# Key preparation of the second attention: 48-column key parts, split on GpSimd, turned in strips of 32 rows

## The chip, the core and the metric

One NeuronCore of a Trainium2 chip runs the whole program. The metric is the device time of one execution in microseconds; lower is better.

## What is computed

Two transformer layers over `x` (1024 tokens, 128 features) with one context of 6404 rows. Only the second cross attention matters for this change:

```python
def _L1_xattn_ref(q, k, v, Wq, bq, Wk, bk, Wv, bv, Wo, bo):
    H, D = (NUM_HEADS, HEAD_DIM)            # 16 heads of 8
    qh = (q @ Wq.T + bq).reshape(B, Nq, H, D).transpose(0, 2, 1, 3)
    kh = (k @ Wk.T + bk).reshape(B, Nkv, H, D).transpose(0, 2, 1, 3)
    vh = (v @ Wv.T + bv).reshape(B, Nkv, H, D).transpose(0, 2, 1, 3)
    scale = D ** (-0.5)
    attn = jax.nn.softmax(jnp.einsum('bhqd,bhkd->bhqk', qh, kh) * scale, axis=-1)
    out = jnp.einsum('bhqk,bhkd->bhqd', attn, vh)
    return out.transpose(0, 2, 1, 3).reshape(B, Nq, C) @ Wo.T + bo

x = x + _L0_xattn_ref(_layernorm(x), ctx_1024, ctx_1024, fside_1xSxS2_0, ...)
x = x + _L0_ffn_ref(_layernorm(x), ...)
x = x + _L1_xattn_ref(_layernorm(x), ctx_1024, ctx_1024, ...)
x = x + _L1_ffn_ref(_layernorm(x), ...)
```

`q` has 1024 rows, `k` and `v` are the 6404 context rows. All is float32.

## The kernel before

The program runs in five functions one after another: `cross_attention_0`, `moe_ffn_0`, `project_keys`, `cross_attention_1`, `moe_by_argmax`. Each gives every engine its own instruction list; the lists meet only at semaphores. `project_keys` is what changes.

**Scores with split numbers.** The second attention multiplies float32 queries and keys as bf16 parts: a number is the sum of a first, a second and a third bf16 part. A head of 8 features thus becomes a slot of 64 contraction rows that holds the part pairs that matter (six of them, 48 rows), rows for the softmax maximum (against ones) and zeros. Two heads make a pair of 128 rows. `kT` holds all keys in this form, [128, 8 pairs, 6404], bf16; `qn` the queries, not yet transposed.

**Chunks.** The context goes through in 13 chunks of 512 rows, four tiles of 128; the last has 260 rows. A chunk c is

- loaded (SyncE), turned by TensorE (`turn_chunk`) and copied to `p_chunkT` by ScalarE (`keep_chunk`);
- projected by TensorE, tile by tile, to keys and values (`project`, two passes per tile as it is float32); VectorE adds the bias to the keys, into `p_kf` (`keep_k`), ScalarE copies the values to `v_nat` (`keep_v`);
- split. ScalarE copies the first part three times into the slots of `p_kn` (`first_part`, L1132), GpSimd subtracts it (`leave`, L976, into the buffer `o_nat`), ScalarE copies the second part twice (`second_part`, L1151), GpSimd writes the third (`third`, L985). `p_kn` has 64 columns per head, of which those behind the parts were set once;
- turned by TensorE, two heads and one tile at a time, 32 transposes of 128 × 128 (`turn_keys`, L1044), into two PSUM banks in turn; a bank takes two pairs of heads over the four tiles, so a chunk fills four banks, b = 0 to 3. `keep` copies them to `kT`: ScalarE b = 0 and 2 (L1159), VectorE b = 1 and 3 (L1228);
- used: for the first unit of the attention, TensorE computes eight score pieces of 512 keys (`piece`, L1057), and VectorE takes the maximum of each (`reduce_piece`, L1213).

**Order.** A step works on several chunks. Step c, in the kernel before, has the pieces of chunk c − 1, the key transposes of chunk c, the split and projection of chunk c + 2 and the turn of chunk c + 3. On TensorE it is laid out by hand in 16 slices: a piece every second slice, the transposes in slices 0 to 7, the projection in 7 to 10, the chunk's turn in 12. Steps 1 to 8 are a hardware loop of four passes with two steps each. Each buffer (`p_kn`, `p_kf`, `p_chunk`, the pieces' banks) exists twice.

**Ahead of the steps** the layer norm of `x` runs (VectorE, with a Sqrt on ScalarE), the queries are projected (L1100), get their bias, are scaled by `tensor_scalar` (L1251) and split: VectorE does heads 0 to 3 (`split_queries`, L954 and L957), GpSimd the other twelve heads in three groups, beside chunks 11 and 12 and after them. `turn_first_queries` (L840) turns heads 0 and 1 of four tiles for the pieces; it stands ahead of step 0 on TensorE.

The attention itself (`cross_attention_1`) has, per slot, two products for the maxima (L1532) and two scores (L1517), which use 64 contraction rows each, and eight products of probabilities with values (L1550), whose 9 output rows go to PSUM partitions from 0, 32, 64 and 96.

## Time and profile before

| | us |
|---|---|
| three runs: 1558.14, 1553.84, 1554.79; median | 1554.79 |
| the profiled execution, its own time | 1555.71 |
| its span in the trace | 1553.9 |
| lies around the span | 1.8 |

Of the profile, the page gives the busy share of each engine over the whole span. PE is TensorE's matmuls, PEld its weight loads, DVE is VectorE, ACT ScalarE, POOL GpSimd. A row of the timeline has the start of a run of equal instructions, the time to the end of the last one, engine and line, what is written from what, how many, and in brackets how long the engine had been idle and what ended it. Rows by line give the count, then the busy time, the mean of one in ns, and the idle time ahead of them. Matmuls are pipelined: the time of one holds its way through the array, so that the distance between starts, not the length of one, is what a further one costs.

### The profile page before, as it was taken

What the parts mean: (1) busy time and instruction counts of PE and PEld (TensorE: products, weight loads), DVE (VectorE), ACT (ScalarE), POOL (GpSimd) and SP (SyncE); (2) the same over time, 40 slices, a digit from 0 to 9 for tenths busy, and PEclk for the clock granted to TensorE, in tenths of its full rate; (3) what the DMA queues carried; (4) which work ended last, traced back from release to release, by engine and by line L of the source; (5) the groups of instructions that cost most, each with busy time, mean ns of one, the idle gap of its engine ahead of it and who ended that gap; (6) DMA issues with size and microseconds to landing.
All of it is one profiled execution on the core that took longest, in us unless ns stands there. A gap on an engine that the chain in (4) does not pass through costs nothing. (4 is left out here: it accounts for less than half of the span.)

```text
span 1553.9 us, 31556 instructions
## 1 busy us (share of the span) xinstructions
PE 1421.9 (92%) x12549; PEld 611.4 (39%) x12549; DVE 1236.6 (80%) x1683; ACT 1074.0 (69%) x1888; POOL 80.9 (5%) x158
## 2 busy tenths in 40 slices
PE   7999999599756689999999999999999999999956
PEld 3667768344544422222222222322222222223224
DVE  5666565644657699999999999999999999998035
ACT  1312111222445459999999999999999999999931
POOL 0000000300122400000000000000000000000010
PEclk9999999699989979999999999999999999999976
DMA  7822400011000010000000000000000000000000
GB/s 243 281 85 89 165 0 1 27 35 47 26 22 24 0 21 1 2 2 1 1 2 1 1 1 2 1 1 1 1 2 1 2 1 2 2 2 1 2 1 14
DMA packets 31740, 43.51 MB, mean 28 GB/s; under 512 B 4469, under 2 KB 27834, under 8 KB 30714
## 3 DMA queue, kind: packets, MB, share of 16 engines
q1 hardware_dynamic: 31610, 41.69, 8.0%
q8 instruction: 92, 1.51, 0.4%
q14 instruction: 38, 0.31, 0.1%
HBM read 41.16 MB, written 0.52 MB: 27 GB/s over the span
## 5 line engine op out<-in xcount | busy, mean ns | idle before, releaser
L1616 ACT ACTIVATE x_probs<-banks 128x512 f32<-128x512 f32 (+1 forms) x1632 | 876.3, 630 | 30.1 <-PE banks L1517 24.6
L1658 DVE TENSOR_REDUCE x_cmax<-banks 128x2 f32<-128x986 f32 x780 | 859.4, 1176 | 11.4 <-PE banks L1532 9.9
L1550 PE MATMUL banks<-x_probs,v_nat 128*9 128x256 f32 x6464 | 511.4, 383 | 2.9 <-ACT x_probs L1616 0.9
L1517 PE MATMUL banks<-x_qb,kT 64*128 64x512 bf16 (+1 forms) x1632 | 323.9, 379 | 3.7 <-ACT x_probs L1616 3.7
L1532 PE MATMUL banks<-kT,x_qa 64*128 64x493 bf16 x1560 | 300.5, 382 | 6.0 <-DVE x_cmax L1658 5.3
L1532 PEld LDWEIGHTS banks<-kT,x_qa 64*128 64x128 bf16 x1560 | 75.1, 93 | 338.5 <-DVE x_cmax L1658 264.3
L1517 PEld LDWEIGHTS banks<-x_qb,kT 64*128 64x128 bf16 (+1 forms) x1632 | 144.1, 94 | 99.9 <-ACT x_probs L1616 45.2
L1550 PEld LDWEIGHTS banks<-x_probs,v_nat 128*9 128x9 f32 x6464 | 96.9, 88 | 206.5 <-issue 180.1
L496 ACT ACTIVATE a_pr<-a_ms,a_nmax 128x6404 f32<-128x6404 f32 x8 | 45.1, 5643 | 148.4 <-DVE a_nmax L393 148.4
L420 DVE COPY a_pT<-banks 128x512 f32<-128x512 f32 (+1 forms) x104 | 69.0, 670 | 57.7 <-PE banks L305 57.7
L326 PE MATMUL banks<-a_pT,a_ctx 128*128 128x128 f32 (+1 forms) x816 | 109.7, 278 | 4.7 <-DVE a_pT L420 4.7
L326 PEld LDWEIGHTS banks<-a_pT,a_ctx 128*128 128x128 f32 (+1 forms) x816 | 99.8, 191 | 7.7 <-DVE a_pT L420 4.5
L1213 DVE TENSOR_REDUCE cmax<-banks 128x512 f32 (+2 forms) x104 | 67.3, 668 | 40.9 <-PE banks L1057 40.2
L299 PE MATMUL banks<-a_kT,a_q_tile 128*128 128x512 f32 (+1 forms) x182 | 77.7, 580 | 0.9 <-DVE a_cmax L441 0.9
L388 DVE CUSTOM_DVE_ANT_0 a_ms<-banks,a_ms 128x512 f32<-128x512 f32 (+1 forms) x91 | 60.1, 670 | 17.4 <-PE banks L299 17.0
L1044 PE MATMUL banks<-identb,p_kn 128*128 128x128 bf16 (+1 forms) x408 | 36.2, 236 | 34.1 <-ACT kT L1159 34.1
L789 DVE TENSOR_TENSOR m_h<-m_silu,banks 128x512 f32<-128x512 f32 x34 | 23.4, 688 | 49.6 <-PE banks L637 48.0
L305 PE MATMUL banks<-ident,a_pr 128*128 128x128 f32 (+1 forms) x408 | 60.2, 273 | 0.0
L1057 PE MATMUL banks<-kT,qa 128*128 (+2 forms) x104 | 42.1, 412 | 12.3 <-DVE cmax L1213 12.2
L726 ACT ACTIVATE m_silu<-banks 128x512 f32<-128x512 f32 x34 | 20.3, 597 | 46.9 <-PE banks L634 46.9
L1641 DVE RECIPROCAL x_rtotal<-x_osum 128x8 f32<-128x8 f32 x16 | 3.1, 195 | 59.8 <-POOL x_osum L1479 59.8
L299 PEld LDWEIGHTS banks<-a_kT,a_q_tile 128*128 128x128 f32 x182 | 33.5, 190 | 41.1 <-issue 31.9
(235 smaller groups left out, 924.9 us busy)
## 6 DMA issues: line engine op xcount, KB each, us to landing
a_ms<-in_fside_1xSxS_dram SPq DMA_DIRECT2D x6, 3202.0 KB, 10.4
a_ms<-in_fside_1xSxS_dram SPq DMA_DIRECT2D x10, 512.0 KB, 4.4
a_chunk<-in_ctx_dram SPq DMA_DIRECT2D x12, 256.0 KB, 3.6
p_chunk<-in_ctx_dram SPq DMA_DIRECT2D x12, 256.0 KB, 2.8
a_ms<-in_fside_1xSxS_dram SPq DMA_DIRECT2D x1, 1154.0 KB, 7.9
m_w<-in_L_ffn_w_gate_dram SPq DMA_DIRECT2D x16, 64.0 KB, 1.8
m_w<-in_L_ffn_w_up_dram SPq DMA_DIRECT2D x16, 64.0 KB, 1.9
m_w<-in_L_ffn_w_down_dram SPq DMA_DIRECT2D x16, 64.0 KB, 1.9
```

The source lines that it names most:

```text
L299: pe.matmul(ps[c % SB][:, 0:n], q_tile[:, slot, :], kT[:, c * BANK:c * BANK + n], start=True, stop=True).then_inc(scores_ready, 1)
L305: mm = pe.transpose(ps[SB + gi % TB][0:rows, j * P:(j + 1) * P], pr[:, slot, kt * P:kt * P + rows], ident[:, :])
L326: mm = pe.matmul(ps[6 + slot][:, 0:P], ctx_nat[0:rows, kt, :], pT[0:rows, (gi - 1) % TB, j * P:(j + 1) * P], start=(kt == 0), stop=(kt == ...
L388: dve.tensor_tensor_reduce(ms[:, slot, at], ps[c % SB][:, 0:n], ms[:, slot, at], 1.0, LOWEST, ALU.add, ALU.max, cmax[:, slot, c:c + 1]).th ...
L420: cp = dve.tensor_copy(pT[:, gi % TB, 0:full * P], ps[SB + gi % TB][:, 0:full * P])
L496: nc.scalar.activation(pr[:, slot, :], ms[:, slot, :], ACT.Exp, bias=nmax[:, slot:slot + 1], accum_out=total[:, slot:slot + 1]).then_inc(p ...
L1213: nc.vector.tensor_reduce(cmax[:, r, bass.ds(c, 1)], ps[SBK + r % 2][:, 0:width(c)], AX_X, ALU.max).then_inc(piece_maxed, 1)
L1517: pe.matmul(bank[0:rows, :], kT[half, pair_of(u), kt * P:kt * P + rows], qb[half, u % 2, :], start=True, stop=True).then_inc(ring_ready, 1)
L1532: mm = pe.matmul(ps[M_BANK + 2 * (n % 2) + h][:, 0:PN], qa[half, u % 2, t * P:(t + 1) * P], kT[half, pair_of(u), k0:k0 + PN], start=True, ...
L1550: mm = pe.matmul(ps[ACC][at:at + HD + 1, first:first + n], vn[0:rows, kt, 2 * pair_of(u) + h, :], probs[0:rows, (u * KT + kt) % PB, h, fir ...
L1616: nc.scalar.activation(probs[0:rows, tile % PB, h, :], bank_of(item)[0:rows, :], ACT.Exp).then_inc(ring_done, 1)
L1658: nc.vector.tensor_reduce(cmax[:, u % 2, job // PIECES, job % PIECES, :], big[:, M_BANK + 2 * (n % 2):M_BANK + 2 * (n % 2) + 2, 0:PN], AX_ ...
```

## The change

`project_keys` is written anew in four respects.

**Layout of the parts.** `p_kn` has 48 columns per head: third part, ones and zeros, first, second, first part again, zeros. A slot of 64 rows comes out of it as two overlapping windows of 32 columns, from column 0 and from column 16. So each part is written once or twice, not up to three times. The queries' parts are put at other places to match (`Q_PARTS`), and the row for the maximum moves from 48 to 8.

**Transposes.** Each transpose takes one window: 32 output rows. Four of them, to PSUM partitions 0, 32, 64 and 96, do what one did: 128 per full chunk, 1,632 in all against 408.

**Who does what.** GpSimd splits the keys alone: two casts, a subtraction, a cast, a subtraction. ScalarE no longer has part copies; it copies banks 0, 1 and 2 to `kT`, VectorE bank 3. The scale goes into the query weights (ScalarE, at their copy) and the bias (GpSimd). VectorE splits only heads 0 and 1 of four tiles, and GpSimd the rest in five groups behind chunks 3 to 7.

**Order.** No hardware loop. A step s has the pieces of chunk s, the key transposes of s + 1, the projection of s + 3 and the turn of s + 4, in eight slots: one piece, 16 transposes, and in each second slot one tile's projection. Step −1 stands ahead of the wait for the split queries.

On TensorE, a steady step in the kernel before, from its first piece (`identb,p_kn` is a key transpose, `p_wT,p_chunkT` a projection, `kT,qa` a piece, `ident,p_chunk` the turn of a chunk):

```order
L1055 ISA
L1057 ISA
L1057 MATMUL banks<-kT,qa 128x512
L510 REGISTER_ALU
L1044 MATMUL banks<-identb,p_kn 128x128 x8
L1055 REGISTER_ALU
L1057 MATMUL banks<-kT,qa 128x512
L1044 MATMUL banks<-identb,p_kn 128x128 x8
L1055 REGISTER_ALU
L1057 MATMUL banks<-kT,qa 128x512
```

And in the changed kernel, step 0, with the turn of the first queries (`identb,q_nat`) ahead of its first piece:

```order
L841 MATMUL banks<-identb,q_nat 128x128 x4
L1038 MATMUL banks<-kT,qa 128x512
L1025 MATMUL banks<-identb,p_kn 32x128 x16
L1008 MATMUL banks<-p_wT,p_chunkT 128x256
L1038 MATMUL banks<-kT,qa 128x512
L1025 MATMUL banks<-identb,p_kn 32x128 x16
L1038 MATMUL banks<-kT,qa 128x512
L1025 MATMUL banks<-identb,p_kn 32x128 x16
L1008 MATMUL banks<-p_wT,p_chunkT 128x256
```

Eight transposes of full width between two pieces have become 16 narrow ones, they now stand behind every piece of a step instead of the first four, and each second time a tile's projection follows.

On ScalarE, one step in the loop of the kernel before:

```order
L1159 ACTIVATE kT<-banks 128x2x512
L1132 ACTIVATE p_kn<-p_kf 128x64x24
L1142 ISA
L1142 ACTIVATE v_nat<-banks 128x64x8
L1151 ACTIVATE p_kn<-o_nat 128x64x16
L1122 REGISTER_ALU
L1124 ACTIVATE p_chunkT<-banks 128x512
```

And a step of the changed kernel, with the head of the next:

```order
L1103 ACTIVATE kT<-banks 128x2x512 x3
L1090 ACTIVATE p_chunkT<-banks 128x512
L1095 ACTIVATE v_nat<-banks 128x64x8
L1103 ACTIVATE kT<-banks 128x2x512 x3
L1090 ACTIVATE p_chunkT<-banks 128x512
```

The two copies into `p_kn` are gone, and a third copy into `kT` has come.

The diff, cut to its core:

```diff
-K_PARTS = [(0, 0, 3), (1, 3, 2), (2, 5, 1)]
-Q_PARTS = [(0, (0, 3, 5)), (1, (1, 4)), (2, (2,))]
-MAX_ROW = 6 * HD
+K_ROWS = 6 * HD
+K_THIRD, K_FIRST, K_SECOND = 0, (2, 4), 3
+ONES_ROW = HD
+Q_PARTS = [(0, 2, 3), (4, 5), (6,)]
+MAX_ROW = HD
+SCALE_1 = float(HD) ** -0.5
...
-        kn = [sb(f"p_kn{i}", [P, GT * HEADS, SLOT], BF16) for i in range(2)]
+        kn = [sb(f"p_kn{i}", [P, GT * HEADS, K_ROWS], BF16) for i in range(2)]
...
+        FIRST = (slice(0, 2), slice(0, QT))
+        OTHERS = [(slice(2, 4), slice(0, QT)), (slice(0, HG), slice(QT, ST))] + [
+            (slice(h, h + HG), slice(0, ST)) for h in range(HG, HEADS, HG)]
 
         @block.gpsimd
         def _(pool):
...
+            def split_keys(c):
+                slot = c % 2
+                pool.wait_ge(k_kept, c + 1)
+                wait(pool, keys_turned, GROUPS * (c - 1))
...
+                for blk in K_FIRST:
+                    last = parts(lambda k, rest, to: nc.gpsimd.tensor_copy(to(blk), k))
+                    last.then_inc(pool_step, 1)
+                    link.n += 1
+                link.sync()
+                link(parts(lambda k, rest, to: nc.gpsimd.tensor_tensor(rest, k, to(K_FIRST[0]), ALU.subtract)))
+                link(parts(lambda k, rest, to: nc.gpsimd.tensor_copy(to(K_SECOND), rest)))
+                parts(lambda k, rest, to: nc.gpsimd.tensor_tensor(to(K_THIRD), rest, to(K_SECOND), ALU.subtract)
+                      ).then_inc(split_done, 1)
+
+            for c in range(CHUNKS):
+                split_keys(c)
+                if 3 <= c < 3 + len(OTHERS):
+                    split_queries(nc.gpsimd, link, *OTHERS[c - 3])
...
-                    if b == 0:
-                        pe.wait_ge(part2, c + 1)
-
-                    wait(pe, kT_kept[b % 2], GROUPS // 2 * c + b // 2)
+                    if b == 0:
+                        pe.wait_ge(split_done, c + 1)
+                    if b == 1:
+                        wait(pe, kT_kept[1], c)
+                    else:
+                        wait(pe, kT_kept[0], 3 * c + max(b - 1, 0))
                 for j, rows in enumerate(tiles_of(c)):
-                    h0 = j * HEADS + 2 * (2 * b + i)
-                    mm = pe.transpose(
-                        ps[KB + b % 2][:, :].bitcast(BF16)[:, i * BANK + j * P:i * BANK + j * P + rows],
-                        kn[slot][0:rows, h0:h0 + 2, :].rearrange("p h r -> p (h r)"), identb[0:rows, 0:rows])
+                    for w in range(4):
+                        head, first = j * HEADS + 2 * (2 * b + i) + w // 2, SLOT // 4 * (w % 2)
+                        mm = pe.transpose(
+                            ps[KB + b % 2][SLOT // 2 * w:SLOT // 2 * (w + 1), :].bitcast(BF16)[
+                                :, i * BANK + j * P:i * BANK + j * P + rows],
+                            kn[c % 2][0:rows, head, first:first + SLOT // 2], identb[0:rows, 0:rows])
...
+            def step(s):
+                for k in range(ROWS_0):
+                    if 0 <= s < CHUNKS:
+                        piece(s, k)
+                    if 0 <= s + 1 < CHUNKS:
+                        turn_keys(s + 1, k // 2, k % 2)
+                    if 0 <= s + 3 < CHUNKS and k % 2 == 0:
+                        project(s + 3, k // 2)
+                    if 0 <= s + 4 < CHUNKS and k == 5:
+                        turn_chunk(s + 4)
...
-            def first_part(c, slot):
...
-            def second_part(c, slot):
...
+            def step(s):
+                for b in range(GROUPS - 1):
+                    if 0 <= s + 1 < CHUNKS:
+                        keep(s + 1, b)
+                    if b == 2 and 0 <= s + 4 < CHUNKS:
+                        keep_chunk(s + 4)
+                if 0 <= s + 3 < CHUNKS:
+                    keep_v(s + 3)
+
+            act.wait_ge(w_turned, 1)
+            nc.scalar.activation(wT[:, 1:3, :], ps[7][:, D:3 * D].rearrange("p (j d) -> p j d", d=D), ACT.Copy)
+            nc.scalar.activation(wT[:, 0, :], ps[7][:, 0:D], ACT.Copy, scale=SCALE_1).then_inc(w_kept, 1)
+            keep_chunk(0)
...
-            nc.vector.tensor_scalar(xn[:, :, :], xn[:, :, :], float(HD) ** -0.5, None, ALU.mult).then_inc(q_scaled, 1)
...
-            split_queries(nc.vector, link, 0)
+            split_queries(nc.vector, link, *FIRST)
             dve.sem_inc(q_split, 1)
+            keep_k(2)
+            keep(0, 3)
...
+            for s in range(CHUNKS):
+                for r in range(ROWS_0):
+                    reduce_piece(s, r)
+                    if r == ROWS_0 - 2 and s + 3 < CHUNKS:
+                        keep_k(s + 3)
+                if s + 1 < CHUNKS:
+                    keep(s + 1, 3)
```

## Rows read from the trace of the kernel before

**Rows 1.** The page, part 1: busy us, share of the span, instructions.

```profile
PE 1421.9 (92%) x12549; PEld 611.4 (39%) x12549; DVE 1236.6 (80%) x1683; ACT 1074.0 (69%) x1888; POOL 80.9 (5%) x158
```

**Rows 2.** Stretches: length, busy PE, PEld, DVE, ACT, POOL (count), granted clock, DMA, GB/s.

```profile
401.40:424.90 23.50, 15.88 (x103) 13.69 (x104) 15.35 (x46) 11.65 (x14) 6.72 (x8) 0.85 0.12 34
424.90:438.60 13.70, 8.86 (x55) 6.36 (x53) 7.11 (x12) 5.98 (x7) 2.31 (x2) 0.75 0.07 20
...
480.90:491.20 10.30, 6.18 (x52) 4.50 (x52) 7.05 (x12) 5.58 (x7) 2.31 (x2) 1.00 0.08 25
491.20:551.70 60.50, 38.99 (x281) 23.24 (x281) 43.76 (x74) 26.66 (x34) 21.91 (x36) 0.89 0.03 7
```

**Rows 3.** Timeline of one steady step: start us, us, engine, line, instructions, idle before.

```profile
480.35 1.48 ACT L1132 ACTIVATE p_kn<-p_kf 128x1536 bf16<-128x1536 f32 x1 [2.96 <-DVE p_kf L1207]
...
483.36 1.06 ACT L1151 ACTIVATE p_kn<-o_nat 128x1024 bf16<-128x1024 f32 x1 [1.04 <-POOL o_nat L976]
...
484.80 1.02 ACT L1159 ACTIVATE kT<-banks 128x1024 bf16 x1
...
485.87 0.62 PE L1044 MATMUL banks<-identb,p_kn 128*128 128x128 bf16 x8 [3.19 <-ACT kT L1159]
...
487.70 1.03 PE L1030 MATMUL banks<-p_wT,p_chunkT 128*128 128x256 f32 x4
...
489.42 0.60 PE L1016 MATMUL banks<-ident,p_chunk 128*128 128x128 f32 x4
489.81 0.68 DVE L1207 TENSOR_TENSOR p_kf<-banks,p_bias 128x512 f32<-128x512 f32 x1
...
490.52 1.48 ACT L1132 ACTIVATE p_kn<-p_kf 128x1536 bf16<-128x1536 f32 x1 [2.88 <-DVE p_kf L1207]
```

**Rows 4.** Groups by line and form, 401.4 to 551.7: busy us, mean ns, idle before.

```profile
L1213 DVE TENSOR_REDUCE cmax<-banks 128x512 f32 x64 | 43.0, 688 | 30.6 <-PE banks L1057 30.0
...
L1159 ACT ACTIVATE kT<-banks 128x1024 bf16 x16 | 16.3, 1020 | 7.3 <-PE banks L1044 7.3
...
L1228 DVE COPY kT<-banks 128x1024 bf16 x16 | 10.9, 682 | 0.0
...
L1142 ACT ACTIVATE v_nat<-banks 128x512 f32 x8 | 4.6, 580 | 0.0
...
L1213 DVE TENSOR_REDUCE cmax<-banks 128x1 f32<-128x260 f32 x8 | 3.1, 424 | 0.6 <-PE banks L1057 0.6
```

**Rows 5.** The same for GpSimd alone, 398 to 553.

```profile
L976 POOL TENSOR_TENSOR o_nat<-p_kf,p_kn 128x512 f32<-128x512 f32 x12 | 13.9, 1155 | 79.2 <-ACT p_kn L1132 79.2
...
L954 POOL CAST q_nat<-p_xnT 128x256 bf16<-128x256 f32 x9 | 3.4, 399 | 0.4
L954 POOL CAST q_nat<-p_xn 128x256 bf16<-128x256 f32 x9 | 3.3, 398 | 0.1
L957 POOL TENSOR_TENSOR p_xnT<-p_xn,q_nat 128x256 f32<-128x256 f32 x3 | 2.0, 670 | 0.2
```

**Rows 6.** Timeline of TensorE in the attention, one slot at 700 us.

```profile
700.37 0.38 PE L1532 MATMUL banks<-kT,x_qa 64*128 64x493 bf16 x2
...
700.59 0.38 PE L1517 MATMUL banks<-x_qb,kT 64*128 64x512 bf16 x2
...
700.89 0.62 PE L1550 MATMUL banks<-x_probs,v_nat 128*9 128x256 f32 x8
```

**Rows 7.** Timeline ahead of the steps, 408 to 419 us.

```profile
408.31 0.69 DVE L1207 TENSOR_TENSOR p_kf<-banks,p_bias 128x512 f32<-128x512 f32 x1 [1.43 <-PE banks L1030]
...
412.80 1.89 PE L1030 MATMUL banks<-p_wT,p_chunkT 128*128 128x256 f32 x8
...
417.02 1.15 POOL L976 TENSOR_TENSOR o_nat<-p_kf,p_kn 128x512 f32<-128x512 f32 x1 [2.87 <-ACT p_kn L1132]
417.05 1.40 DVE L957 TENSOR_TENSOR p_xnT<-p_xnT,q_nat 128x256 f32<-128x256 f32 x1
...
418.89 0.40 PE L840 MATMUL banks<-identb,q_nat 128*128 128x128 bf16 x4 [4.20 <-DVEq L1256]
```

More of the change, by code:

```diff
@@ L926, in _ @@
             ctx_rows = a["ctx_1024"][0]
-            with sp.Fori(1, NCH // 2) as i:
-                for slot in range(2):
-                    sp.wait_ge(chunk_turned, 2 * i + slot - 1)
-                    ahead.load_chunk(sp, a, 2 * i + slot, slot)
+            for c in range(2, NCH):
+                sp.wait_ge(chunk_turned, c - 1)
+                ahead.load_chunk(sp, a, c, c % 2)
             sp.wait_ge(chunk_turned, NCH - 1)
-            sp.dma_start(chunk[:, 0, 0:LAST_TILES - 1, :],
+            sp.dma_start(chunk[:, NCH % 2, 0:LAST_TILES - 1, :],
@@ L946, in q_rows @@
+            sp.dma_start(chunk[0:KR, NCH % 2, LAST_TILES - 1, :], ctx_rows[KF * P:NK, :]
+                         ).then_inc(chunk_in[NCH % 2], 16)
+        def q_rows(heads, tiles, blk):
+            hg, h0 = heads.start // HG, heads.start % HG
+            rows = qn[:, hg * ST * HG:(hg + 1) * ST * HG, blk * HD:(blk + 1) * HD].rearrange(
                 "p (t h) d -> p t h d", h=HG)
-        def split_queries(eng, link, hg):
-            heads = slice(HG * hg, HG * hg + HG)
-            src = qf[:, :, heads, :]
-            rest = qleft[:, :, heads, :]
+            return rows[:, tiles, h0:h0 + heads.stop - heads.start, :]
@@ L980, in third @@
-            def third(c, slot):
-                wait_alone(pool, part1, c + 1, pool_passed)
-                wait_alone(pool, left_ready, c + 1, pool_passed)
-                for first, n, rows in put_rows(tiles_of(c)):
-                    hs = slice(first * HEADS, (first + n) * HEADS)
-                    ins = nc.gpsimd.tensor_tensor(kn[slot][0:rows, hs, 5 * HD:6 * HD], left[0:rows, slot, hs, :],
-                                                  kn[slot][0:rows, hs, 3 * HD:4 * HD], ALU.subtract)
-                ins.then_inc(part2, 1)
@@ L989, in step @@
[L989 to L1007 removed]
+                link(nc.gpsimd.memset(kn[i][:, :, ONES_ROW:ONES_ROW + HD], 0.0))
@@ L1198, in _, with keep_k @@
             link = Link(dve, dve_step)
-            def keep_k(c, slot):
+            def keep_k(c):
                 dve.wait_ge(kv_ready, c + 1)
-                wait(dve, left_ready, c - 1)
-                for first, n, rows in put_rows(tiles_of(c)):
-                    dst = kf[0:rows, slot, first * HEADS:(first + n) * HEADS, :].rearrange(
+                wait(dve, split_done, c - 1)
+                for first, n, rows in put_rows(c):
+                    dst = kf[0:rows, c % 2, first * HEADS:(first + n) * HEADS, :].rearrange(
                         "p (j h) d -> p j (h d)", h=HEADS)
```

245 lines of the change are left out of this document (74 added, 171 removed).

## The prediction

> **What bounds the kernel now.** I read the page first: TensorE, VectorE and ScalarE are all busy for most of the span, GpSimd hardly [rows 1]. These shares belong to the long second attention, which the change does not touch. So I cut the span into stretches [rows 2]: the stage that prepares keys runs from 401.4 to 551.7 us, 150.3 us in all: 23.5 us until the first score piece, one slow step of 13.7 us, then steps of some 10.3 us each. In such a step TensorE is busy 6.2 us, VectorE 7.1, ScalarE 5.6 and GpSimd 2.3: no engine is full, so a chain through several of them sets the period.
>
> The timeline of one step shows the chain [rows 3]. ScalarE copies the first key part (480.35, 1.48 us), GpSimd subtracts, ScalarE copies the second part (483.36, 1.06) and a chunk, and only then, at 484.80, a quarter of the transposed keys (1.02). TensorE, idle 3.19 us for that copy, goes on at 485.87, projects the chunk two steps ahead until 489.4, VectorE adds the bias at 489.81, and ScalarE starts the next first part at 490.52: 10.17 us after the last one. The copies on ScalarE stand in the path twice.
>
> **The change: ScalarE.** Both part copies go, a third key copy comes. Per chunk: 3 × 1.02 for keys, 0.58 for v, and as much for the equally large chunk, 4.2 us [rows 4]; before, 2 × 1.02 + 1.48 + 1.06 + 2 × 0.58 = 5.7. It is no longer in a loop with GpSimd: a key copy waits for transposes only. Hidden, if the period is over 4.5.
>
> **GpSimd.** Per chunk two subtractions of 1.155 us [rows 5] and three casts of 512 elements, which the trace lacks. 256-element casts take 0.40, the subtraction grows from 0.67 to 1.155 for twice the elements; lower bound 0.40, upper bound 1.155 (as a subtraction). I take 0.62, near the cast's own row, since it has one input. Sum 2.3 + 1.9 + 0.3 for the waits between = 4.5 us. The queries of four heads cost (3.3 + 3.4 + 2 × 2.0)/3 = 3.6 us (the second group of subtractions is as long as the one shown), behind chunks 5, 6 and 7: 8.1 us in those steps, 0.4 over the period below, 1.2 us in all. The split of a chunk starts when its bias add ends and is wanted a period later, a slack of some 3 us. It hides. If that cover goes, see the rivals.
>
> **VectorE.** 8 maxima × 0.688, one bias add 0.68, one key copy 0.68 instead of two [rows 4]: 6.9 us per step. All read PSUM, so I expect no clash with GpSimd in the steps.
>
> **TensorE.** A chunk had 32 transposes of 128 columns; it gets 128 of 32 output rows each, four for what one did; 1,224 more in the kernel. In the steady step eight old ones took 0.62 us from the first start to the last end with 0.22 for one, so (0.62 − 0.22)/7 = 0.057 us apart [rows 3]. Price of a new one: lower bound a quarter of that, 0.014, if four in the four column strips run side by side; upper bound 0.057, if they queue. The nearest row is the attention's product with 9 output rows, also in four strips [rows 6]: 8 of them, 256 columns f32, take 0.62 us, and one lasts 0.38, so the last starts 0.24 after the first. A 256-column f32 pass takes (1.03 − 0.38)/3 = 0.22 alone [rows 3]. Eight passes within 0.24 + 0.22 is two rounds of four side by side. I take 0.014: 16 transposes between two pieces cost 0.23 us. What the row does not show is the weight load: 9 columns there, 32 here.
>
> The Trainium skill speaks against that value. Its page TensorE: Matmul & The Clock Gate (section Wait — 56ns, not 53.3ns?) says that starts never come closer than about 25 ns; by it, an estimate, 128 transposes cost 3.2 us a chunk. The trace disagrees for strips, with the eight starts above. Its page TensorEngine Tiling (section Restrictions) says that column tiling switches the fast weight load off; no run here shows what that costs at 32 columns.
>
> The same rows give a price for going between full-width work and strips. From the last 512-column score pair (700.59) to the strips (700.89) are 0.30 us, of which 0.21 are its stream (the pair before it, 700.37 to 700.59, is 0.22 away); 0.09 us are left, with nothing waited for. The new step changes over twice between pieces: 0.18.
>
> Now the step, in eight slots of one score piece (0.21) and 16 transposes: a slot without projection 0.21 + 0.23 + 0.18 = 0.62; with a tile's projection (two passes, 0.43) or the chunk's turn (0.60 for four, so about 0.43 apart) 1.05. Five of 1.05, three of 0.62: 7.1 us of TensorE.
>
> A stall adds to it. Count from the end of slot 6, where the projection ends: 0.2 until its result, then on VectorE the bias add, the eighth maximum, the key copy and the next step's first maximum, 4 × 0.68: at 2.95 the third piece of the next step may start. TensorE comes to it sooner, even with its wait for the copy of v, which follows the bias add. From there slots 2 to 6 take 4 × 1.05 + 0.62 = 4.8. Period 2.95 + 4.8 = **7.7 us**, against 10.3.
>
> **Start.** Before, the first piece stands at 424.9 [rows 2], and the first transposes only at 419, since TensorE sat 4.20 us waiting for the query split on VectorE [rows 7]. Now the transposes of chunk 0 stand ahead of that wait. The second projection ends at about 414.7 as before; GpSimd has split chunk 0 by 413.5, since its bias add ended at 408.31 + 0.69 [rows 7]. The step then takes 5.0 us without pieces plus 0.4 of waits, then query turn and copy 1.0: first piece at 421.2. The query split itself is a quarter of the old one (2 heads × 4 tiles); alone about 1.5 us, but it meets GpSimd: VectorE's subtraction at 417.05 took 1.40 and ended 0.28 after GpSimd's of 417.02 [rows 7], so it waited for it. Eight operations with up to 1.1 us of wait each end between 417 and 421, still by then. The scale multiplication goes, which only shortens that path; the scaling of weights and bias is small and early; the Sqrt stands later on ScalarE by two weight copies and a chunk copy, about 1 us at most, which I cost at nothing as the projection hides it.
>
> **Sum.** Start 19.8 + ten steps × 7.7 + two steps without projections, bound by VectorE at 9 × 0.68 = 6.1, so 12.2 + the last eight half-width maxima 3.7 (3.1 busy, 0.6 idle [rows 4]) + 3.4 for one step at a lower clock (before, 13.7 against 10.3, at a granted clock of 0.75 on the mean, a mix of the 1.2 and the 2.4 GHz level [rows 2]) = 116.1 us, against 150.3. Gain 34.2. The profiled execution took 1555.7 against the median 1554.8, so the forecast is 1554.8 − 34 = **1521 us**. Unrolling removes register and branch instructions; before, no wait of the chain ends on one, so I give it nothing.
>
> **Rivals.**
> *Transposes two at a time* (the weight loads of 32 columns bound it; also about where the 25 ns rule lands). 64 × 0.057 = 3.6 us a chunk, slots 0.84 and 1.27. Period 2.95 + 4 × 1.27 + 0.84 = 8.9, the late steps 6.8, start 1.7 later: gain 19.5, **1535 us**. For it: loads longer than in the row. Against: the next load starts under a running matmul.
> *No overlap: slower.* Strips queue, at 0.057 each: 7.3 us a chunk, slots 1.30 and 1.73, period 12.5, late steps 10.4, start 5.3 later. 19.8 + 5.3 + 125 + 20.8 + 3.7 + 3.4 = 178, so 28 us more, **1582 us**. It decides where TensorE passes the old period: 0.038 us per transpose. Against it speak rows 6.
> *Changeovers cost nothing*: VectorE bounds at 6.9 us, no slow step: 19.8 + 69 + 12.2 + 3.7 = 105, **1509 us**.
> *GpSimd becomes the bound*: each cast 1.155, a chunk 6.1, the queries 8 × 0.67 = 5.4; 11.5 in three steps, 3.8 over the period each, less 1.5 of slack: 10 us lost, **1531 us**.
> *Not what it says*: if keys were not ready when wanted and the chain only moved, period 10: within 0.3% of before.
>
> **Chances.** Forecast 0.50, two at a time 0.18, GpSimd 0.08, free changeovers 0.08: faster by over 0.3% (4.7 us, about what a measurement of this kernel can tell from no change) 0.84. No difference 0.03. Slower 0.13. The range takes in all faster cases with the casts' and transposes' bounds around them: 1508 to 1542.
>
> **What would show it.** Piece to piece of the same number 7.7 us apart; 16 transposes between pieces in about 0.23 us between first and last start, their starts in fours; 0.09 idle at each changeover; GpSimd's five operations in 4.5 us; VectorE over 85% busy in the stage; the first piece near 421. A gap over 20 ns between each transpose and the next, or the stage ending after 530, would make it wrong.

## The result, and the profile after

The changed kernel takes 1521.92 us (median of 4 runs, 1519.82 to 1522.75) against 1556.47 us for the kernel before on the same chip (4 runs, 1553.84 to 1559.08): a ratio of 0.9777, 95% interval 0.9757 to 0.9796. That is faster by 34.6 us; 1521 was forecast.

The page's first part, of the profiled execution (span 1520.2 us):

```profile
PE 1427.0 (94%) x13733; PEld 603.8 (40%) x13773; DVE 1225.8 (81%) x1667; ACT 1058.1 (70%) x1876; POOL 109.5 (7%) x220
```

Against [rows 1] there are 1,184 more TensorE instructions recorded, for 5 us more of busy time. GpSimd does 29 us more and ScalarE 16 less. Nothing in this line says 34 us. The stretches do (length, busy PE, PEld, DVE, ACT, POOL with their counts, granted clock, DMA share, GB/s), from the stage's start at 400.0 us:

```profile
400.00:419.41 19.41, 14.64 (x199) 10.80 (x200) 14.08 (x42) 9.95 (x16) 12.52 (x19) 1.00 0.20 56
419.41:427.25 7.84, 7.23 (x145) 4.21 (x148) 5.22 (x8) 3.56 (x4) 2.93 (x3) 1.00 0.05 14
427.25:435.43 8.18, 7.34 (x153) 4.21 (x148) 6.48 (x11) 4.16 (x5) 5.89 (x13) 1.00 0.11 31
...
505.93:511.60 5.67, 4.84 (x110) 2.51 (x104) 5.67 (x10) 1.81 (x3) 0.00 (x0) 1.00 0.02 3
```

The first piece is ready to load its weights at 419.41, 19.4 us after the start. The next chunk's first piece stands at 427.25; from there seven steps are 8.18 long, and the last ones 8.22, 7.07, 6.13 and 5.67. The last maxima end at 515.6. The stage takes 115.6 us instead of 150.3 [rows 2]: 34.7 us less, the whole gain. In a steady step TensorE is now busy for 7.3 of 8.2 us, where it was busy for 6.2 of 10.3, and its granted clock is 1.00 in every row, where [rows 2] have 0.75 and 0.89.

One steady step on TensorE, from its first piece to its third (the record of the second, near 428.8, is missing) and on to the next step (start, us, engine, line, form, count, idle time before and its releaser). `kT,qa` is a piece, `p_kn` the key transposes, `p_wT,p_chunkT` a projection:

```profile
427.25 0.39 PE L1038 MATMUL banks<-kT,qa 128*128 128x512 bf16 x1
427.57 0.41 PE L1025 MATMUL banks<-identb,p_kn 128*32 128x128 bf16 x16
428.28 0.67 PE L1008 MATMUL banks<-p_wT,p_chunkT 128*128 128x256 f32 x2 [0.30 <-ACT v_nat L1095]
429.09 0.41 PE L1025 MATMUL banks<-identb,p_kn 128*32 128x128 bf16 x16
429.43 0.39 PE L1038 MATMUL banks<-kT,qa 128*128 128x512 bf16 x1
429.75 0.41 PE L1025 MATMUL banks<-identb,p_kn 128*32 128x128 bf16 x16
430.09 0.70 PE L1008 MATMUL banks<-p_wT,p_chunkT 128*128 128x256 f32 x2
430.63 0.38 PE L1038 MATMUL banks<-kT,qa 128*128 128x512 bf16 x1
...
432.47 0.38 PE L1038 MATMUL banks<-kT,qa 128*128 128x512 bf16 x1
...
435.44 0.39 PE L1038 MATMUL banks<-kT,qa 128*128 128x512 bf16 x1
```

Read the distances between starts, not the durations, since these overlap. Sixteen transposes last 0.41 us where one lasts 0.22 (next fence), so the last starts 0.19 after the first: 13 ns each. From a piece to its transposes are 0.32 us, of which the piece's stream takes 0.21; from there to the projection 0.34; from the projection to the next piece 0.54. The slot from 429.43 to 430.63 is 1.20 us long, where 1.05 was forecast, and the two from 430.63 to 432.47 take 1.84, where 0.62 and 1.05 were.

The only wait on another engine within the step is the one for the copy of v, 0.30 us. Step 0, the one of 7.84 us, has no such wait: its first projection (420.07) stands at its usual distance behind the transposes. So TensorE's own work fills 7.84 of the 8.18 us, and 0.34 are the delay by that wait. The third piece of a step (437.62 in the next one, by its weight load) stands at its usual 0.34 behind its transposes and waits for nothing, but not by much: VectorE ends the maximum that it needs at 437.47.

The groups by line and form, 401 to 520 us (busy us, mean ns of one, idle time before them), which answer to [rows 4] and [rows 5]:

```profile
L1161 DVE TENSOR_REDUCE cmax<-banks 128x1 f32<-128x512 f32 x96 | 63.9, 687 | 15.1 <-PE banks L1038 14.3 <-remote 0.8
L1025 PE MATMUL banks<-identb,p_kn 128*32 128x128 bf16 x1600 | 41.2, 222 | 8.1 <-issue 3.5 <-ACT qa L1132 1.7 <-DVE cmax L1161 0.6
L1103 ACT ACTIVATE kT<-banks 128x1024 bf16<-128x1024 bf16 x36 | 36.9, 1024 | 34.7 <-PE banks L1025 34.7
...
L974 POOL CAST p_kn<-p_kf 128x512 bf16<-128x512 f32 x24 | 14.0, 614 | 25.8 <-DVE p_kf L1147 25.6
L978 POOL TENSOR_TENSOR o_nat<-p_kf,p_kn 128x512 f32<-128x512 f32 x12 | 13.9, 1158 | 1.0
```

The cast on GpSimd that the trace of before did not have takes 0.614 us. GpSimd, ScalarE and VectorE all sit idle ahead of their work and wait for TensorE, or for what TensorE feeds: VectorE's 14.3 us are waits for pieces.

### The profile page after: what moved, and what is told of

The parts are those of the page before. It is cut to its first block and busy times, and to the rows that moved or that the text cites. A ratio compares the mean times of both kernels' runs of the same rounds, so it can differ in the third digit from the quotient of the medians.

```text
span 1520.2 us, 33554 instructions
## 1 busy us (share of the span) xinstructions
PE 1427.0 (94%) x13733; PEld 603.8 (40%) x13773; DVE 1225.8 (81%) x1667; ACT 1058.1 (70%) x1876; POOL 109.5 (7%) x220
## 5 line engine op out<-in xcount | busy, mean ns | idle before, releaser
L1161 DVE TENSOR_REDUCE cmax<-banks 128x1 f32<-128x512 f32 (+1 forms) x104 | 67.0, 667 | 15.2 <-PE banks L1038 14.3
L1400 POOL CAST q_nat<-x_nmax 128x8 bf16<-128x8 f32 x16 | 3.5, 221 | 871.5 <-DVE x_nmax L1594 859.6
L1103 ACT ACTIVATE kT<-banks 128x1024 bf16<-128x1024 bf16 (+1 forms) x39 | 38.7, 992 | 38.1 <-PE banks L1025 38.1
```

The lines of the kernel that those rows point to most:

```text
L1161: nc.vector.tensor_reduce(cmax[:, r, c:c + 1], ps[SBK + r % 2][:, 0:width(c)], AX_X, ALU.max).then_inc(piece_maxed, 1)
```

## The experiments

Each kernel is the changed one with one edit, except the one that starts from the kernel before. Ratios are to the kernel before.

**1. In what order the strips are filled.**

```diff
-                for j, rows in enumerate(tiles_of(c)):
-                    for w in range(4):
+                for w in range(4):
+                    for j, rows in enumerate(tiles_of(c)):
```

> The changed kernel, with the 16 transposes between two pieces ordered by strip (four tiles for PSUM partitions 0 to 31, then four for 32 to 63, and so on), where they went round the four strips. Theory (the transposes are cheap because neighbours go to different strips and run side by side): neighbours now queue in the same strip, up to 0.055 us each, a slot costs 0.4 to 0.6 us more, the period goes from 8.2 to 11 to 12.5 us, and the kernel takes 1555 to 1580 us. Rival (the array picks what it can run, or the weight loads set the pace anyway): no change, 1522 us.

Measured: 1531.00 us (1527.53 to 1532.73), ratio 0.9837 [0.9814, 0.9861], which neither the theory nor the rival had. The steady step of TensorE, then its last step:

```profile
452.50 0.44 PE L1025 MATMUL banks<-identb,p_kn 128*32 128x128 bf16 x16
452.87 0.39 PE L1038 MATMUL banks<-kT,qa 128*128 128x512 bf16 x1
...
508.48 1.34 PE L1025 MATMUL banks<-identb,p_kn 128*32 128x128 bf16 x12
```

Four transposes in a row into the same strip cost 0.44 us for sixteen instead of 0.41, and the period goes from 8.18 to 8.36 us: 2 us in the kernel. So the time of a group does not hang on neighbours going to different strips. The other 7 us come from one place that no theory had. The last chunk ends in a tile of 4 rows. In the change its transposes stand together at the end of a group, and twelve transposes take this long:

```profile
506.25 0.41 PE L1025 MATMUL banks<-identb,p_kn 128*32 128x128 bf16 x12
```

In strip order the 4-row tile comes once per strip, and the twelve take 1.34 us. That is six more changes between 128 rows and 4 for 0.93 us, 0.15 us each if all of it is put down to the changes; over eight groups 7.4 us, and the step is 12.77 instead of 5.67 us.

**2. How many strips.** In each slot only two strips, 0 and 1 or 2 and 3, for both halves of the pair; as many transposes as in the change.

```diff
-                    for w in range(4):
+                    for i, w in ((0, 2 * half), (0, 2 * half + 1), (1, 2 * half), (1, 2 * half + 1)):
```

> Each slot turns keys into two of the four column strips only (32-column strips 0 and 1 in even slots, 2 and 3 in odd ones, for both halves of the pair), with as many transposes as the change has. Theory (a narrow transpose costs about 14 ns to issue whichever strip it goes to): sixteen stay at 0.23 us, the period stays at 8.18 us, 1521 to 1523 us. Rival (transposes of different strips run beside each other, and the short time comes from four strips at work): sixteen into two strips take about twice 0.23 us, at least six slots a step pay 0.2 us more, the period goes to 9.4 us or more and the whole to about 1536 us.

Measured: 1538.35 us (1537.15 to 1538.82), ratio 0.9876 [0.9854, 0.9898]. TensorE in a steady step:

```profile
459.87 0.62 PE L1026 MATMUL banks<-identb,p_kn 128*32 128x128 bf16 x16
460.43 0.39 PE L1039 MATMUL banks<-kT,qa 128*128 128x512 bf16 x1
460.75 0.62 PE L1026 MATMUL banks<-identb,p_kn 128*32 128x128 bf16 x16
```

The rival holds: sixteen now take 0.62 us, so starts lie (0.62 − 0.22)/15 = 27 ns apart, with two strips at work, and 13 ns with four. In both, one strip takes a transpose every 51 to 53 ns, near the 57 ns of a full-width one [rows 3]. A narrow transpose is not cheap in itself; four strips take one each in the time of one full-width transpose. With experiment 1: what counts is how many each strip gets in a group, not in which order. The period was 9.59 us. Eight groups at 0.22 us more on top of TensorE's own 7.84 are 9.6; the wait for the copy of v no longer shows in the steady steps, since TensorE now comes to it later.

**3. How many changeovers.** The two groups of transposes of a bank stand together, in the odd slots; the projections stay in the even ones.

```diff
-                    if 0 <= s + 1 < CHUNKS:
-                        turn_keys(s + 1, k // 2, k % 2)
...
+                    if 0 <= s + 1 < CHUNKS and k % 2 == 1:
+                        turn_keys(s + 1, k // 2, 0)
+                        turn_keys(s + 1, k // 2, 1)
```

> The changed kernel, with 32 transposes in each second slot and the projection in the others: 8 changeovers a step, not 16. Theory (each changeover costs some 0.1 us and TensorE sets the period from the third to the seventh piece): 0.5 to 0.6 us for changeovers and 0.3 for weight loads go, the period falls from 8.2 to 7.1 us, near VectorE's 6.9, and the kernel takes 1509 to 1513 us. Rival (the period is VectorE's or ScalarE's): within 2 us of 1522; the copies to kT then come later in the step and may even lengthen it.

Measured: 1513.68 us (1511.19 to 1514.38), ratio 0.9731 [0.9712, 0.9749], an interval that lies apart from the change's; the period is 7.37 us, where 7.1 was expected. TensorE:

```profile
449.72 0.38 PE L1038 MATMUL banks<-kT,qa 128*128 128x512 bf16 x1
450.03 0.63 PE L1025 MATMUL banks<-identb,p_kn 128*32 128x128 bf16 x32
450.60 0.39 PE L1038 MATMUL banks<-kT,qa 128*128 128x512 bf16 x1
450.82 0.59 PE L1008 MATMUL banks<-p_wT,p_chunkT 128*128 128x256 f32 x2
451.25 0.38 PE L1038 MATMUL banks<-kT,qa 128*128 128x512 bf16 x1
```

The same 128 transposes per chunk, half as many groups. Two slots, one of each kind, take 1.53 us (449.72 to 451.25) instead of 1.84. What is gone from them is two changes between strips and full width and one place where a projection stands behind strips: 0.31 us for three, 0.10 each on the mean. The rows show the last one alone: behind a piece, a projection's two passes take 0.43 us to the next piece (450.82 to 451.25), as forecast. Behind strips they take 0.54 (430.09 to 430.63 above). So a projection pays 0.11 us for standing behind strips, beside the 0.11 of the changeover itself. The period gained 0.81 us and not all that the slots gave, since the stall part grew: TensorE now waits 0.57 us for the copy of v.

**4. The projection ahead of the transposes.** In a slot: piece, projection, transposes.

```diff
+                    if 0 <= s + 3 < CHUNKS and k % 2 == 0:
+                        project(s + 3, k // 2)
+                    if 0 <= s + 4 < CHUNKS and k == 5:
+                        turn_chunk(s + 4)
                     if 0 <= s + 1 < CHUNKS:
                         turn_keys(s + 1, k // 2, k % 2)
-                    if 0 <= s + 3 < CHUNKS and k % 2 == 0:
-                        project(s + 3, k // 2)
-                    if 0 <= s + 4 < CHUNKS and k == 5:
-                        turn_chunk(s + 4)
```

> The changed kernel, with a tile's projection and the chunk's turn right behind the piece and the narrow transposes after them. The number of changeovers between full width and strips stays at 16 a step, but the float32 weight load of a projection (0.19 us) can now run under the piece. Theory (each projection that follows strips shows some 0.1 us of its first weight load): three of them lie in the part of the period that TensorE sets, so 0.3 us less per step, 1518 to 1519 us. Rival (VectorE's chain or the wait for the copy of v sets the period): no change or up to 3 us more, since the transposes of slot 0 now queue behind the projection that waits for v.

Measured: 1518.50 us (1515.76 to 1520.25), ratio 0.9765 [0.9745, 0.9784], period 8.02 us.

```profile
452.68 0.39 PE L1038 MATMUL banks<-kT,qa 128*128 128x512 bf16 x1
452.90 0.59 PE L1008 MATMUL banks<-p_wT,p_chunkT 128*128 128x256 f32 x2
453.43 0.41 PE L1025 MATMUL banks<-identb,p_kn 128*32 128x128 bf16 x16
453.77 0.39 PE L1038 MATMUL banks<-kT,qa 128*128 128x512 bf16 x1
```

The slot is 1.09 us (452.68 to 453.77) instead of 1.20: the second 0.11 is gone, the two changeovers stay. The weight loads (PEld) show what is gone. In the changed kernel, where the projection's first matmul starts at 430.09:

```profile
430.09 0.30 PEld L1008 LDWEIGHTS banks<-p_wT,p_chunkT 128*128 128x128 f32 x2
```

and in this one, where it starts at 452.90:

```profile
452.68 0.41 PEld L1008 LDWEIGHTS banks<-p_wT,p_chunkT 128*128 128x128 f32 x2
```

Behind a piece, the projection's first load starts 0.22 us ahead of its matmul and lies under the piece. Behind strips it starts with its matmul, and nothing covers it.

The period gains only 0.16 us. Three slots gain 0.1 each (the fourth projection waits for the copy of v in any case) and the one with the chunk's turn 0.04; the first slot gives back 0.14, since the projection comes to that wait earlier and its transposes now stand behind it, and the small rest goes in the slots without projection. No piece of these steady steps waits for VectorE. The medians of this kernel and of the change are 3.4 us apart and the intervals of their ratios overlap, so the size rests on the traces.

**5. Does GpSimd bound?** One subtraction more per chunk, its result written over.

```diff
+                link(parts(lambda k, rest, to: nc.gpsimd.tensor_tensor(rest, k, to(K_FIRST[0]), ALU.subtract)))
```

> The changed kernel, with GpSimd's first subtraction of each chunk done twice (same inputs, same result): 1.16 us more of GpSimd per chunk, 5.8 in all against a period of 8.2. Theory (GpSimd hides): 1 us at the start, where the first transposes wait for it, and 0 to 2 us behind the three large query groups: 1523 to 1525 us. Rival (GpSimd is in the path of each step): 13 x 1.2 = 15 us more, 1537.

Measured: 1521.82 us (1519.33 to 1523.77), ratio 0.9773 [0.9751, 0.9795]: as the change. The period is 8.18 us but for one step of 9.10, behind the large query groups: there TensorE waits 1.19 us for GpSimd's third part. So GpSimd is hidden, with over a microsecond to spare in the steps without queries and less where they lie. The idle time in the change says so as well, on GpSimd's timeline in a step without queries:

```profile
487.98 1.16 POOL L980 TENSOR_TENSOR p_kn<-o_nat,p_kn 128x512 bf16<-128x512 f32 x1
493.04 1.17 POOL L974 CAST p_kn<-p_kf 128x512 bf16<-128x512 f32 x2 [3.90 <-DVE p_kf L1147]
```

**6. Does VectorE bound?** Key copies two and two, one more on VectorE and one less on ScalarE.

```diff
...
-                for b in range(GROUPS - 1):
+                for b in range(0, GROUPS, 2):
...
+                    if r == 4 and s + 1 < CHUNKS:
+                        keep(s + 1, 1)
```

> The changed kernel, with the four key copies of a chunk shared as before, two on ScalarE and two on VectorE (the added one behind the fifth maximum). VectorE has 7.5 us a step in place of 6.9. Theory (in the stretch from the third to the seventh piece VectorE waits for TensorE, 1.2 us a step): the copy fits in there for the most part, 0 to 3 us more, 1522 to 1525. Rival (VectorE bounds the step): 12 x 0.68 = 8 us more, 1530.

Measured: 1520.61 us (1519.46 to 1523.57), ratio 0.9770 [0.9749, 0.9792], period 8.18 us, late steps 6.57 and 5.82 instead of 6.13 and 5.67. So 0.68 us more on VectorE do nothing to the period, and 1.02 less on ScalarE neither. The clause of the change that gives ScalarE three copies of four is worth nothing that shows by itself.

**7. The wait for the queries in its old place**, ahead of step −1.

```diff
-            step(-1)
             pe.wait_ge(q_split, 1)
             turn_first_queries(pe, qn, identb, ps[SBK], qa_turned)
+            step(-1)
```

> The changed kernel, with the turn of the first queries, and so the wait for their split, ahead of step -1 on TensorE, as in the kernel before. Theory (about 5 us of the gain come from letting chunk 0's transposes pass that wait): step -1 starts near 416.5 in place of 410.7, the copies of the turned queries then hide, and the kernel takes 4 to 6 us more, 1526 to 1528. Rival (the start is bound by the chunks' chain): no change. If the idle time drops TensorE's clock, up to 3 us more on top.

Measured: 1527.67 us (1524.41 to 1529.12), ratio 0.9812 [0.9790, 0.9834]; the first piece at 425.5 us, 26.4 after the stage's start (399.2 here) against 19.4 in the change, and the period 8.18. TensorE ahead of it:

```profile
415.25 0.60 PE L841 MATMUL banks<-identb,q_nat 128*128 128x128 bf16 x4 [5.26 <-DVEq L1181]
415.78 0.62 PE L1025 MATMUL banks<-identb,p_kn 128*32 128x128 bf16 x16
416.33 1.22 PE L1008 MATMUL banks<-p_wT,p_chunkT 128*128 128x256 f32 x2
...
421.54 0.41 PE L1025 MATMUL banks<-identb,p_kn 128*32 128x128 bf16 x16
```

This is the wait of [rows 7] again, now 5.26 us. And the step behind it runs slowly at first: the same sixteen transposes take 0.62 and later 0.41, two passes of a projection 1.22 and in a steady step 0.70. TensorE has fallen to the lower clock in its idle time. The order is worth 6 us by the medians and 7 by the first piece, part of it by not idling.

**8. The kernel before with its loops written out**, for what unrolling does alone.

```diff
-            with pe.Fori(0, (LOOP_TO - LOOP_FROM) // 2) as i:
+            for i in range((LOOP_TO - LOOP_FROM) // 2):
```

and the same on the other engines.

> The kernel before, its hardware loops in the key stage written out, nothing else changed. Theory (the chain over ScalarE and GpSimd sets the period of 10.2 us, and no register or branch instruction lies in it): within 2 us of the kernel before. Rival (the loop's register instructions and branches cost time): 3 to 8 us faster.

Measured: 1563.01 us (1555.88 to 1569.00, 12 runs), ratio 1.0043 [1.0027, 1.0060]: 0.4% slower than with loops, which neither the theory nor the rival had. The stretches, in the form of [rows 2]:

```profile
452.40:462.20 9.80, 6.07 (x52) 4.51 (x52) 6.95 (x12) 5.44 (x7) 2.31 (x2) 1.00 0.10 27
462.20:474.70 12.50, 9.04 (x52) 6.54 (x52) 7.09 (x12) 5.46 (x7) 2.31 (x2) 0.73 0.07 21
```

and TensorE in the second of them:

```profile
463.15 0.61 PE L1044 MATMUL banks<-identb,p_kn 128*128 128x128 bf16 x8
...
466.82 1.04 PE L1044 MATMUL banks<-identb,p_kn 128*128 128x128 bf16 x8 [2.85 <-ACT kT L1159]
```

A step at full clock takes 9.8 us where the loops had 10.17 to 10.3, so unrolling gives some 0.4 us a step. But in other steps the clock falls in the idle time ahead of the key copy, and eight transposes take 1.04 us instead of 0.61. Four steps of 11.1 to 12.5 us eat the gain and more. The idle time alone does not decide it: a wait of 2.85 us stands in the steps of 9.8 us too, and one of 3.19 in the steady step of [rows 3], with a granted clock of 1.00. Unrolling is no part of the 34 us by itself; what it is worth together with the rest of the change was not run.

**9. Is it the narrow layout?** Keys in 64 columns and full-width transposes, with all else of the change: the parts that the 48 columns spare are two more casts per chunk on GpSimd.

```diff
-K_ROWS = 6 * HD
-K_THIRD, K_FIRST, K_SECOND = 0, (2, 4), 3
+K_ROWS = 8 * HD
+K_THIRD, K_FIRST, K_SECOND = 0, (2, 4, 6), (3, 5)
...
-                    for w in range(4):
...
+                    h0 = j * HEADS + 2 * (2 * b + i)
...
```

> The changed kernel, with keys of 64 columns per head (first part three times, second twice, as its two windows laid one behind the other) and one full-width transpose where four narrow ones were: 32 per chunk, no changeovers. GpSimd gets two casts more per chunk, 5.7 us in place of 4.5. Theory (strips cost what their changeovers cost): TensorE has 5.4 us a step, VectorE bounds it at 6.9 to 7.0; GpSimd, with the queries 9.3 us in three steps, gives some 5 us back: 1513 to 1518 us. Rival (TensorE's time does not matter): 1522 us or more by GpSimd.

Measured: 1514.88 us (1511.13 to 1517.45), ratio 0.9739 [0.9718, 0.9760]: no slower than the narrow layout, but some 6 us faster ((0.9777 − 0.9739) × 1556), with intervals that just touch; its stage is 6.4 us shorter in the traces. The period is 6.85 us, but three steps take 10.97, 7.64 and 9.29 us. A steady and the longest step, then TensorE in the longest:

```profile
444.30:451.20 6.90, 5.92 (x53) 4.33 (x52) 6.29 (x11) 4.16 (x5) 6.47 (x13) 1.00 0.13 37
451.20:462.20 11.00, 7.77 (x55) 5.39 (x52) 6.57 (x11) 4.16 (x5) 10.36 (x18) 0.84 0.09 24
```

```profile
454.73 0.49 PE L1028 MATMUL banks<-identb,p_kn 128*128 128x128 bf16 x4 [3.23 <-POOL p_kn L984]
```

Four full-width transposes do what sixteen narrow ones do, without a changeover. GpSimd is busy for 10.36 of 11.0 us there, and the clock dips in the 3.23 us for which TensorE waits for it. The narrow layout buys GpSimd two casts a chunk, which this kernel needs only where query splits lie, and pays for them in changeovers in every slot. With half the changeovers (experiment 3) the narrow layout is no slower than this one: 1513.68 us against 1514.88, and a stage of 107.6 us against 109.6, from its first instruction to the last maxima. So the loss lies in the many changes and in the projections behind strips, not in the strips themselves.

**10. The same with the queries spread**, the three large groups cut in halves behind six chunks.

```diff
-            (slice(h, h + HG), slice(0, ST)) for h in range(HG, HEADS, HG)]
+            (slice(h, h + 2), slice(0, ST)) for h in range(HG, HEADS, 2)]
...
```

> The full-width key preparation, with the three large groups of query splits cut in halves that lie behind chunks 5 to 10 instead of 5, 6 and 7. Theory (with full-width keys VectorE sets a period of 6.85 us, and the three long steps of 10.97, 7.64 and 9.29 us come from GpSimd's queries): GpSimd has 5.3 + 2.0 = 7.3 us of work on six chunks, no step is over 7.6 us, and about 5 us of the 7.4 us excess go: 1509 to 1511 us. Rival (the long steps are something else, such as GpSimd and VectorE hindering each other): as many microseconds are lost in other steps, 1514 to 1515 us.

Measured: 1516.26 us (1512.13 to 1517.48), ratio 0.9728 [0.9705, 0.9751]: no better. The long steps are now 8.18, 9.84 and 7.88 us. GpSimd, 440 to 520 us:

```profile
L974 POOL CAST p_kn<-p_kf 128x512 bf16<-128x512 f32 x21 | 12.1, 616 | 0.5
...
L940 POOL CAST q_nat<-p_xnT 128x128 bf16<-128x128 f32 x19 | 5.2, 293 | 0.8
```

It hardly idles. It had no slack to spread into, and halves cost more: two casts of 128 elements take 0.59 us, one of 256 elements 0.40 [rows 5]. The forecast bound of 7.3 us a step was too low: on GpSimd's timeline a chunk's split and half a group of queries take 8.18 us (448.65 to 456.83), of which the half has 2.8, not 2.0, since each instruction has a fixed share.

**11. The same, and all four key copies on ScalarE.**

```diff
-                for b in range(GROUPS - 1):
+                for b in range(GROUPS):
...
-                if s + 1 < CHUNKS:
-                    keep(s + 1, 3)
```

> As the full-width kernel with spread queries, and all four key copies of a chunk on ScalarE. Theory (VectorE bounds the full-width version at 8 x 0.68 + 0.68 + 0.69 = 6.8 us): without its copy VectorE's floor is 6.15 us, ScalarE's 5.3 us, GpSimd's 5.3 us (7.3 where queries lie); steps without queries go to 6.2 to 6.4 us, those with them stay at 7.3, and the whole gains 2 to 3 us more: 1507 to 1509 us. Rival (the chain of keys, copy, keys over two banks becomes the bound): each of the four copies then waits for the one before, steps of 6.8 us or more, the whole no better than the spread version.

Measured: 1512.51 us (1511.10 to 1518.11), ratio 0.9715 [0.9691, 0.9739]; the intervals of this kernel and of the two before it overlap, and its runs lie up to 7 us apart. The traces decide: the stage takes 111.9 us here, 110.7 in experiment 10 and 109.6 in experiment 9. The period rose from 6.85 to 7.34 us, so the theory is wrong. The rival names another cause than the rows show (ScalarE and TensorE):

```profile
441.23 1.02 ACT L1102 ACTIVATE kT<-banks 128x1024 bf16<-128x1024 bf16 x1 [0.30 <-PE banks L1025]
442.15 0.59 ACT L1094 ACTIVATE v_nat<-banks 128x512 f32<-128x512 f32 x1
442.88 0.67 PE L1012 MATMUL banks<-p_wT,p_chunkT 128*128 128x256 f32 x2 [1.25 <-ACT v_nat L1094]
```

The fourth key copy stands ahead of the copy of v, and the projection waits for v. The wait grew from 0.63 us in experiment 9 to 1.25, more than the period's 0.5. As the period grew with less work on VectorE, VectorE's busy time alone did not set the 6.85 us either.

## Why the prediction was right

The sum, term by term, forecast and measured:

| Term | forecast | measured |
|---|---|---|
| start to the first piece | 19.8 | 19.4 |
| ten steps with projections | 10 × 7.7 = 77 | 7.84 + 7 × 8.18 + 8.22 + 7.07 = 80.4 |
| two late steps | 12.2 | 6.13 + 5.67 = 11.8 |
| last maxima | 3.7 | 4.0 |
| one step at a lower clock | 3.4 | 0 |
| stage | 116.1 | 115.6 |

**The mechanism is right in the main.** The loop between ScalarE and GpSimd is gone, and TensorE sets the step. In the first third of a step the forecast let the third piece wait for four operations on VectorE, with TensorE there sooner. In the trace both arrive together: VectorE is done 2.68 us behind slot 6, as its operations start 0.60 apart and not 0.68, and TensorE comes at 2.83 without waiting, after its own longer slots and the 0.34 of the copy of v. The wait that shows is therefore that of the projection, over the bias add and the copy of v. The sign that VectorE is over 85% busy in the stage missed: 6.48 of 8.18 us are 79%.

**The narrow transpose** was taken at 0.014 us and cost 0.013. Experiment 2 adds the test that the attention's row could not give: with two strips it costs 0.027, and the kernel lands at 1538 us, about where the rival *two at a time* stood (1535). That rival's reason was the weight load, and experiment 2 says nothing for or against it at four strips; the 13 ns starts do speak against it. The rule of about 25 ns between starts in the Trainium skill (TensorE: Matmul & The Clock Gate, section Wait — 56ns, not 53.3ns?) does not hold here.

**The period is mis-sized, by 0.48 us a step.** The failed step is "The new step changes over twice between pieces: 0.18", and with it "a slot without projection 0.62, with a tile's projection 1.05". Slots 2 to 6 take 5.36 us against 4.8: 0.15, 0.14 and 0.13 more in the three slots with a projection, 0.09 in the one with the chunk's turn and 0.03 in the one with neither. A changeover costs about 0.11, not 0.09, and a projection behind strips another 0.11 that the forecast lacked; three times 0.15 and 0.04 in each of the other two would be 0.53. Experiments 3 and 4 show both by taking them away. The rest of the step was 2.82 against 2.95, as said above. That the attention's row showed 0.09 is no contradiction: no projection stood behind those strips.

The rows of the weight loads, in experiment 4, show where the time lies: at a changeover a load starts with its matmul and not under the one before. A load of 128 bf16 columns lasts 97 ns and the projection's f32 load 188 ns, so a bare load of the first kind would account for the 0.11 of a changeover, and the 91 ns by which the second kind is longer for most of the second 0.11. That the loads are the cause, and not a pause that delays load and matmul alike, was not tested. The Trainium skill says that a change of tiling mode drains TensorE (TensorEngine Tiling, section Tiling Modes). The traces agree in so far as each such change has a price: 0.10 us for one between full width and strips (experiment 3), and 0.15, as counted in experiment 1, for one between 128 rows and 4.

**The slow step did not come.** "3.4 for one step at a lower clock" assumed that the fall seen before would come again. It came in idle time: experiments 7, 8 and 9 each have it behind 2.9 to 5.3 us without work (though not behind every such wait, see experiment 8), and the changed kernel, whose longest wait in the steady steps is 0.3 us, has none. So the right total owes something to two errors of opposite sign, 3.4 us each. Had I drawn the consequence of my own point that TensorE no longer idles, the sum would have been 3.4 us less, 1517.6.

**Start.** The gain of the new order was put at 3.7 us against the first piece of before, and was 4.1. The closeness is again luck of two opposite errors. The second chunk's projection was to end as before, 13.3 us after the stage's start, and ended at 10.8; from there to the first piece it took 8.6 us, not 6.5, with 1.17 us of waiting for a copy of v, more changeovers and a slower turn of the queries (1.8 us, forecast 1.0). Some 1.9 of the 2.5 us come from a point that the forecast priced at nothing, the place of the Sqrt on ScalarE. The Sqrt, with its table load and its wait for VectorE's statistics, used to stand ahead of the first chunk's copy. TensorE's first projections in the kernel before:

```profile
405.01 3.19 PE L1030 MATMUL banks<-p_wT,p_chunkT 128*128 128x256 f32 x8 [2.11 <-ACT p_chunkT L1124]
```

and in the changed kernel, where the wait is short and the clock does not fall:

```profile
401.75 1.97 PE L1008 MATMUL banks<-p_wT,p_chunkT 128*128 128x256 f32 x8 [0.35 <-ACT p_chunkT L1090]
```

The other 0.6 are most of a wait of 0.94 us for VectorE's two copies of the turned `xn` (L1244), of which the changed kernel gives one to ScalarE.

Experiment 7 prices the order of step −1 alone at 6 us and more, since in the old place the wait is longer than it was (5.26 against 4.20 us): with GpSimd busy with keys, VectorE's split of the first queries ends 16.0 us after the stage's start.

**GpSimd** was right in the cast (0.614 against 0.62) and in being hidden, by experiment 5; a large group of queries took 3.9 us, not 3.6. That it has slack holds for the narrow layout alone. **VectorE** at 6.9 us a step is not the bound, by experiment 6. In experiment 9 it comes near: it is idle for 0.4 us of the 6.85, and experiment 11 says that its busy time is not the whole reason. The rival *changeovers cost nothing* had said 1509 us from 6.9 us a step; the kernel with none of them has that period and loses 7 us in three steps to GpSimd.

**What is the gain made of?** Not narrow transposes (experiment 9 gains more without them), not unrolling alone (experiment 8), not three copies on ScalarE (experiment 6). At the start 4.1 us were gained net, by the order of step −1 and the earlier projections. The rest is what all the fast versions share: splitting on one engine, a chunk ahead, so that no key copy waits for a part copy, and TensorE without idle time and at full clock. No run takes the parts of this bundle apart: neither the old split in the new order nor the new split in the old order was timed, nor the clock alone; the one slow step of [rows 2] is 3.4 us of it.

## What to carry to other kernels

A chain that goes back and forth between two engines that are each half idle is the place to look first: here the whole sequence went to one engine, a slow one, and started further ahead. Use column strips where many narrow products stand together, fill all four strips, and do not mix them with full-width work: each change costs about 0.1 us here, as much as seven or eight narrow transposes. And time the plain layout beside the clever one: here it was the faster one until another engine ran out of time, and the narrow layout caught up only when its transposes were grouped.

## What the runs showed of the hardware

- Sixteen narrow transposes take nearly the same time in two orders over four strips (0.41 and 0.44 us), but over two strips their starts lie twice as far apart as over four (27 and 13 ns).
- At a change from strips to full width the next weight load starts with its matmul (both at 430.09); between full-width products it starts 0.22 us ahead (452.68 and 452.90).
- Six more changes between transposes of 128 rows and of 4 rows in the same strips make twelve transposes take 1.34 us instead of 0.41, about 0.15 us a change.
- An f32 projection of two passes takes 0.43 us behind a full-width product and 0.54 behind strips.
- A GpSimd cast from f32 to bf16 takes 0.61 us for 512 elements, 0.40 for 256 and 0.29 for 128, and a subtraction of 512 takes 1.16.
- Written-out loops saved some 0.4 us in each step at full clock, and still gave a slower kernel: four steps fell to a granted clock of 0.73 to 0.85.
